# Sixteen steps of a two-layer graph kernel in straight tables, the loop from the seventeenth, and score rows spread from the scores themselves

### What is the reference?

```python
def _L0_gnn_ref(x, A_shape, w, a):
    y = x @ w
    s = y @ a
    A = jnp.tanh((s[..., :, None] + s[..., None, :]) / 8.0) * 8.0
    A = jnp.where(A >= 0, A, 0.1 * A)
    A = jnp.exp(A) * A_shape
    A = A / jnp.sum(A, axis=-1, keepdims=True)
    A = A * jnp.sum(A_shape, axis=-1, keepdims=True)
    return A @ x @ w

def _L1_gnn_ref(X, A, Wv, bv, aw, ab, Wk, bk):
    Xw = X @ Wv + bv
    sj, si = Xw @ aw[:d, 0], Xw @ aw[d:, 0]
    e = jax.nn.leaky_relu(sj[:, None, :] + si[:, :, None] + ab[0], negative_slope=0.2)
    alpha = A * jnp.exp(e)
    transition = alpha / (jnp.sum(alpha, axis=-1, keepdims=True) + 1e-12)
    H, Xk = 0, X
    for k in range(3):
        H = H + Xk @ Wk[k] + bk[k]
        Xk = jnp.einsum('bij,bjd->bid', transition, Xk)
    return jax.nn.relu(H)

# x, adj: 32 graphs of 256 x 256, float32
x = _layernorm(x + _L0_gnn_ref(x, adj, w, a))
return _layernorm(x + _L1_gnn_ref(x, adj, Wv, bv, aw, ab, Wk, bk))
```

### Which lines change?

`FIRST`, the step with which the loop begins, goes from 8 to 16; steps 8 to 15 get straight tables with orders of their own on all engines, and the loop runs twice instead of three times. The tables of the start and of the end are reordered too. `embed` still takes the full-precision form for steps 0 to 7 (`FULL`) and the split one from step 8. For the spreads on TensorE, the scores, broadcast along the free axis, are now the stationary operand and the identity the moving one; ScalarE's diagonals and their tiles are gone. SyncE now sends the first layer's score rows of steps 4 and 5 alone (`send_s0`), and `turn` has waits of its own in the straight part. Not shown below: the rest of the tables of TensorE and SyncE, all of those of ScalarE and GpSimd, and most of VectorE's; `spread_s1` changes as `spread_s0` does.

```diff
 P = 128
 SLOTS = 4
 RING = 8
-FIRST = 8
+FIRST = 16
+FULL = 8
 TURNED = 2
...
-            with eng.Fori(1, BLOCKS + 1) as q:
+            with eng.Fori(FIRST // RING, B // RING) as q:
                 for u in range(RING):
                     for step, back in steps:
-                        step(Graph(q, u + FIRST - RING, back))
+                        step(Graph(q, u, back))
...
 
                 done(sp, low_ready, g)
+                for weighed in (weighed2, weighed1, weighed0):
+                    first(sp, weighed, g, -SLOTS)
                 sp.sem_inc(turn_begun, 1)
...
-                      (next_rows, 4), (next_rows, 5), (next_x, 4), (next_xT, 6), (next_adj, 4), (next_rows, 6),
-                      (next_xT, 7), (send_s0, 4), (next_x, 5)))
+                      (next_rows, 4), (next_xT, 6), (next_rows, 5), (next_adj, 4), (next_rows, 6), (next_x, 4),
+                      (next_xT, 7), (send_s0, 4), (spread_pair, 4), (send_s0, 5), (next_xT, 8), (next_xT, 9),
+                      (next_adj, 5), (turn, 2), (spread_pair, 5), (next_rows, 7), (turn, 3), (next_adj, 6),
...
+                      (spread_pair, 11), (next_xT, 15), (send_pair, 12), (next_rows, 14), (turn, 9)))
...
             def embed(g, bank_sem=h_ready, ahead=-3):
 
-                if isinstance(g.number, int):
+                full = isinstance(g.number, int) and g.number < FULL
+                if full:
                     landed(pe, xT_landed, g)
                 else:
-                    done(pe, xT_low_ready, g, -FIRST)
+                    done(pe, xT_low_ready, g, -FULL)
                 freed(pe, g, bank_sem, ahead)
...
             def spread_s0(g, bank_sem, ahead=0):
-                pe.wait_ge(diagonal0_ready, g.number + 1)
-                freed(pe, g, bank_sem, ahead)
-                for t in range(T):
-                    last = nc.tensor.matmul(s0_banks[g.number][:, t:N:T], ones[:, :], diagonal0[:, g.number, t, :],
+                done(pe, s0_ready, g)
+                freed(pe, g, bank_sem, ahead)
+                for t in range(T):
+                    last = nc.tensor.matmul(s0_banks[g.number][:, t:N:T], scores[:, g.slot, 2, t:t + 1].to_broadcast([P, P]), identity32[:, :],
                                             start=True, stop=True)
                 last.then_inc(row0_spread, 1)
...
             straight(((embed, 0, None), (embed, 1, None), (spread_s0, 0, None), (embed, 2, y_kept, -2),
-                      (spread_s0, 1, None), (weigh_v, 0, None), (embed, 3, y_kept, -2), (attend0, 0),
-                      (turn_top, 0, tanh0, 0), (spread_s0, 2, None), (attend0, 1), (spread_top, 0, top_scaled, 0),
-                      (embed, 4, h_ready, -4), (spread_s0, 3, v_kept, -3), (attend0, 2), (embed, 5),
+                      (spread_s0, 1, None), (weigh_v, 0, None), (spread_s0, 2, None), (embed, 3, y_kept, -2),
+                      (attend0, 0), (spread_s0, 3, v_kept, -3), (turn_top, 0, tanh0, 0), (attend0, 1),
+                      (embed, 4, h_ready, -4), (spread_top, 0, top_scaled, 0), (attend0, 2), (embed, 5),
                       (turn_first, 0, tanh0, 2), (attend0, 3), (need_W10, None), (weights0, 0, tanh0, 1),
                       (turn_first, 1, XT_kept, -1), (need_W2, None), (weights2, 0, h_ready, 1), (embed, 6),
-                      (weights1, 0, XT_kept, 1), (weights2, 1, G_kept, -1), (spread_s1, 0, up_ready, 0),
-                      (weights1, 1), (attend0, 4), (weights2, 2, G_kept, -1), (weights1, 2), (spread_s1, 1, z1, -1),
-                      (hop1, 0), (embed, 7), (hop2, 0, tanh0, 3), (weights2, 3), (attend0, 5), (need_w_parts, None)))
+                      (spread_s1, 0, up_ready, 0), (weights2, 1, G_kept, -1), (weights1, 0, XT_kept, 1),
+                      (weights0, 1), (attend0, 4), (weights2, 2, G_kept, -1), (spread_s1, 1, z1, -1), (weights1, 1),
+                      (hop1, 0), (embed, 7), (weights2, 3), (weights1, 2), (attend0, 5), (weights0, 2), (hop1, 1),
+                      (need_w_parts, None), (embed, 8), (weights1, 3), (weights2, 4), (hop2, 0, tanh0, 3),
+                      (attend0, 6), (hop2, 1), (hop1, 2), (embed, 9), (weights0, 3), (attend0, 7), (weights1, 4),
+                      (weights2, 5), (embed, 10), (hop1, 3), (hop2, 2), (weights2, 6), (weights0, 4), (attend0, 8),
...
+                      (hop2, 7), (embed, 15), (hop1, 8), (weights1, 10), (weights0, 8), (hop2, 8), (weights2, 11),
+                      (attend0, 13)))
...
-                      (hop1, -3), (weights1, -2), (spread_s1, -1, z1, -1), (hop1, -2, U_ready, -1), (hop2, -3),
-                      (weights1, -1), (hop1, -1, U_ready, -1), (hop2, -2), (weights0, -1), (hop2_halves, -1)), B)
...
+                      (weights2, -1), (hop2, -4), (hop1, -3), (spread_s1, -1, z1, -1), (weights0, -1),
+                      (hop1, -2, U_ready, -1), (hop2, -3), (weights1, -1), (hop1, -1, U_ready, -1), (hop2, -2),
+                      (hop2_halves, -1)), B)
...
-            def make_diagonal(target, column, ready):
-                act.wait_ge(id_step, 8)
-                for t in range(T):
-                    last = nc.scalar.activation(target[:, t, :], identity32[:, :], ACT.Copy, scale=column[:, t:t + 1])
-                last.then_inc(ready, 1)
...
-                      (moments1, -3), (add_V1, -1), (residual1, -2), (relu_add, -2), (keep_V0, -1), (stats1, -2),
...
+                      (stats1, -4), (keep_V0, -1), (add_V1, -2), (residual1, -3), (moments1, -4), (relu_add, -3),
+                      (stats1, -3), (add_V1, -1), (moments1, -3), (residual1, -2), (relu_add, -2), (stats1, -2),
                       (moments1, -2), (last_rows, -1)), B)
```

More of the change, by code:

```diff
@@ L34, in graph_layers_kernel @@
     C = D // P
-    assert N == D == 2 * P and K == 3 and (B - RING) % RING == 0
-    BLOCKS = (B - RING) // RING
+    assert N == D == 2 * P and K == 3 and B % RING == FIRST % RING == 0
     pair_row = nc.dram_tensor("pair_row", [B, 2, N], F32, kind="Internal").ap()
@@ L88, in graph_layers_kernel @@
                         (W[:, 0], 0, 2 * D + 2, 3 * D + 2))
-        diagonal0 = sb("diagonal0", [P, 4, T, P])
-        diagonal1 = sb("diagonal1", [P, 6, T, P])
         xT_in = sb("xT_in", [P, SLOTS, C, N])
@@ L188, in graph_layers_kernel @@
         negated0, negated1 = sem("negated0"), sem("negated1")
-        diagonal0_ready, row0_spread = sem("diagonal0_ready"), sem("row0_spread")
-        diagonal1_ready, row1_spread = sem("diagonal1_ready"), sem("row1_spread")
+        row0_spread, row1_spread = sem("row0_spread"), sem("row1_spread")
         block = ctx.enter_context(nc.Block())
@@ new lines, in _ @@
+                      (next_adj, 5), (turn, 2), (spread_pair, 5), (next_rows, 7), (turn, 3), (next_adj, 6),
+                      (next_x, 5), (send_pair, 6), (next_x, 6), (next_adj, 7), (spread_pair, 6), (send_pair, 7),
+                      (next_x, 7), (turn, 4), (next_rows, 8), (next_adj, 8), (next_xT, 10), (next_rows, 9),
+                      (spread_pair, 7), (next_rows, 10), (next_adj, 9), (next_x, 8), (send_pair, 8), (next_xT, 11),
+                      (next_xT, 12), (turn, 5), (next_adj, 10), (spread_pair, 8), (next_rows, 11), (turn, 6),
@@ L330, in _ @@
+                      (next_xT, 13), (send_pair, 9), (next_adj, 11), (spread_pair, 9), (send_pair, 10), (next_x, 9),
+                      (next_xT, 14), (turn, 7), (next_rows, 12), (next_rows, 13), (spread_pair, 10), (next_x, 10),
+                      (next_adj, 12), (next_x, 11), (send_pair, 11), (turn, 8), (next_x, 12), (next_x, 13),
+                      (spread_pair, 11), (next_xT, 15), (send_pair, 12), (next_rows, 14), (turn, 9)))
             steady(sp, ((next_rows, 1), (spread_pair, 4), (turn, 6), (send_pair, 3), (next_xT, 0), (next_x, 2),
@@ L331, in _ @@
                         (next_adj, 3)))
[L332 to L335, removed]
+            straight(((spread_pair, -4), (next_adj, -3), (next_rows, -1), (turn, -6), (next_adj, -2), (send_pair, -3),
+                      (spread_pair, -3), (turn, -5), (send_pair, -2), (spread_pair, -2), (next_adj, -1), (turn, -4),
+                      (next_x, -2), (send_pair, -1), (spread_pair, -1), (next_x, -1), (turn, -3), (turn, -2),
+                      (turn, -1), (store_halves, -1)), B)
@@ L458, in spread_s1 @@
             def spread_s1(g, bank_sem, ahead=0):
-                n = s1_index[g.number]
-                pe.wait_ge(diagonal1_ready, n + 1)
+                done(pe, s1_ready, g)
                 freed(pe, g, bank_sem, ahead)
                 for t in range(T):
-                    last = nc.tensor.matmul(s1_banks[g.number][:, t:N:T], ones[:, :], diagonal1[:, n, t, :],
+                    last = nc.tensor.matmul(s1_banks[g.number][:, t:N:T], scores[:, g.slot, 1, t:t + 1].to_broadcast([P, P]), identity32[:, :],
                                             start=True, stop=True)
@@ L518, in _ @@
```

(126 more changed lines are left out.)

### What does the profiler show before the change?

One profiled execution on the slowest core, in us unless ns is written; L12 is line 12 of the kernel. 1 busy time (PEld: TensorE's weight loads), 2 busy tenths in 40 slices (PEclk: granted clock), 3 DMA queues, 4 the chain that ended last, 5 costly groups with the idle time before them and its releaser, 6 DMA issues.

```text
span 372.8 us, 8072 instructions
## 1 busy us (share of the span) xinstructions
PE 358.3 (96%) x2377; PEld 315.7 (85%) x2377; DVE 304.4 (82%) x893; ACT 276.8 (74%) x628; POOL 214.6 (58%) x363
## 2 busy tenths in 40 slices
PE   8987998999999999999999999999999999999992
PEld 8866877888888888888888888888888888888881
DVE  1488358888889988889889988889889988878785
ACT  1878947878778678788778687887868777777462
POOL 1245516677666577676646676766656664544533
PEclk9999999999999999999999999999999999999997
DMA  7993294666656756567565556766555645312022
GB/s 197 386 340 67 48 228 114 195 192 194 195 169 161 187 120 178 179 193 197 193 173 139 151 140 194 200 190 188 178 171 155 152 142 114 59 29 58 28 77 94
DMA packets 68581, 59.32 MB, mean 159 GB/s; under 512 B 42832, under 2 KB 44496, under 8 KB 68560
## 3 DMA queue, kind: packets, MB, share of 16 engines
q1 hardware_dynamic: 62320, 49.36, 48.5%
q10 hardware_dynamic: 6240, 9.71, 7.3%
HBM read 42.73 MB, written 8.45 MB: 137 GB/s over the span
## 4 chain that ended last, share of the span: by engine, by line
PE 86%; DMA 3%; DVE 3%; ACT 3%; SPq 1%; POOL 1%; issue 1%; ACTq 0%; POOLq 0%
PE p L381 21%; PE pX L426 15%; PE pU L436 14%; PE pY L371 13%; PE pX L381 11%; PE pY L358 9%; DMA ab_all<-in_ab 2%; DMA pair_all<-pair_row 2%; PE pY L350 1%; SPq L266 1%; ACT E L555 1%; ACT Wh L665 1%; ACT X L563 1%; PE pX L371 1%; DVE top L813 1%
## 5 line engine op out<-in xcount | busy, mean ns | idle before, releaser
L381 PE MATMUL p<-Wh,XT 128*128 128x256 f16 x512 | 93.9, 272 | 0.0
L770 POOL TENSOR_TENSOR E<-E,adj_in 128x512 f32<-128x512 f32 x32 | 41.3, 1290 | 67.2 <-ACT E L569 67.2
L381 PE MATMUL p<-Wl,XT 128*128 128x256 f16 x256 | 69.5, 271 | 0.0
L371 PE MATMUL pY<-y,E 128*128 128x257 f32 x248 | 59.6, 382 | 2.4 <-ACT y L633 1.8
L426 PE MATMUL pX<-G,E 128*128 128x257 f32 x256 | 61.0, 381 | 0.0
L436 PE MATMUL pU<-U,E 128*128 128x256 f32 x248 | 58.6, 379 | 0.0
L645 ACT ACTIVATE res<-H,shift,rstd 128x256 f32<-128x256 f32 x62 | 33.8, 592 | 32.4 <-POOL shift L730 32.4
L774 POOL TENSOR_TENSOR E<-E,adj_in 128x512 f32<-128x512 f32 x32 | 46.0, 1439 | 19.7 <-ACT E L596 19.7
L381 PEld LDWEIGHTS p<-Wh,XT 128*128 128x128 f16 x512 | 49.5, 97 | 7.1 <-issue 0.2
L371 PEld LDWEIGHTS pY<-y,E 128*128 128x128 f32 x248 | 46.2, 196 | 7.9 <-POOL E L770 2.6
L426 PEld LDWEIGHTS pX<-G,E 128*128 128x128 f32 x256 | 48.0, 196 | 4.5
(11 more groups left out here) (126 smaller groups left out, 768.3 us busy)
## 6 DMA issues: line engine op xcount, KB each, us to landing
xT_in<-in_xT SPq DMA_DIRECT2D x32, 256.0 KB, 5.8
adj_rows<-in_adj SPq DMA_DIRECT2D x32, 256.0 KB, 6.4
adj_in<-in_adjT SPq DMA_DIRECT2D x32, 256.0 KB, 6.2
x_in<-in_x SPq DMA_DIRECT2D x32, 256.0 KB, 6.0
result<-res ACTq DMA_DIRECT2D x31, 256.0 KB, 2.8
pair_all<-pair_row SPq DMA_DIRECT2D x28, 256.0 KB, 4.9
W<-in_Wk ACTq DMA_DIRECT2D x1, 768.0 KB, 12.3
XT<-X SPq DMA_TRANSPOSE x30, 2.8
```

Of the source, the lines that this page charges most:

```text
L371: last = nc.tensor.matmul(bank[:, t, 0:D + 1], E0[:, g.slot, j, t:N:T], y[:, g.slot, j, :], start=(j == 0), stop=(j == T - 1))
L381: last = nc.tensor.matmul(bank[:, t, 0:hi - lo], XT[:, g.slot, xp, t, c, :], wp[:, c, lo:hi], start=(n == 0), stop=(n == 3 * C - 1))
L770: nc.gpsimd.tensor_tensor(E0[:, g.slot], E0[:, g.slot], adj_in[:, g.place], ALU.mult).then_inc(E0_ready, 1)
```

### What were the times without the change?

| | |
|---|---|
| time, median of 3 runs | 373.18 us (372.35 to 373.21) |
| the profiled execution | 374.83 us, its span 372.8 us |
| busy in the span | TensorE 358.3 us, VectorE 304.4, ScalarE 276.8, GpSimd 214.6 |
| TensorE busy, 0 to 60 us | 8.76, 9.24, 7.72, 9.49, 10.00 and 7.79 us of 10 each |
| TensorE busy, 80 to 300 us | 20.00 of 20 us in each stretch |
| TensorE busy, 300 to 360 us | 10.00 of 10 us in each stretch |
| TensorE busy, 360 to 373 us | 5.42 of 13 us, granted clock 0.79 (1.00 before) |
| VectorE busy, 100 to 120 us | 18.12 of 20 us |
| ScalarE busy, 20 to 40 us | 8.88 and 8.95 us of 10 |

### Did it help?

The edit cost 1.0% of the run time.

The kernel after takes 376.27 us, the median of 5 executions (375.46 to 377.45); the kernel before, beside it, 372.92 us (371.74 to 373.21). The ratio is 1.0103, with a 95% interval of 1.0074 to 1.0132: slower by 1%, where 371.2 us had been forecast. The profiled execution of after took 375.46 us, its shortest, with a span of 373.4 us; TensorE is busy for 357.7 us of it.

What follows compares the result with a forecast made beforehand. The span was taken as TensorE's work plus its gaps, busy for 358.3 of 372.8 us. A gain of 2.6 us at the start less 0.65 us at the end, about 2 us, gave 371.2 us, range 368.8 to 374.0.

Steps and rivals of the forecast that it cites:

- The gains read from the first profile (2.6 us): Start: three TensorE gaps go (diagonal 0.4 us, score row 1.3 us, turn 0.9 us), about 2.6 us in all.
- 0.4 us for the first spread's diagonal: Start: ScalarE's diagonals go, and with them the 0.4 us for which the first spread waited.
- 0.9 us for a turn: Start: the turn of step 3, queued behind ScalarE's wait for step 5's score row, no longer costs 0.9 us.
- 1.3 us behind a late score row: Start: step 5's score row goes out earlier, so TensorE's 1.3 us wait for the ScalarE activation behind it goes.
- the rest of the start would stay as it was: Start: the change acts on three gaps; the 1.8 us before the sixth embedding stays, nothing counted for it.
- The 1.8 us before the embedding of step 5: Start, sixth embedding: 1.8 us stays, as it follows attend0 of step 2 through the same bank in both orders.
- only the start and the end could move: Whole span: TensorE does the same products, without gaps between 80 and 360 us; only start and last dozen can move.
- the strongest counter-case: Steps 8 to 15: TensorE waits once or twice for VectorE, early 2.6 us lost, tail loss remains: 374.5 us; slower 0.18.
- the early gain: Start: the 2.6 us forecast from three removed gaps, which the counter-case has given back in steps 8 to 15.
- A loss of 0.65 us: End: last weights0 moves before last whole hop2, VectorE starts 1.31 us later; keep_V0, 0.66 us, leaves the path; net about 0.65.

### Why was the prediction wrong, point by point?

The main cause of the measured outcome: the new orders of the tables make TensorE, which does the same products, wait in steps where it had not waited. By the traces that costs about 1.7 us up to the loop and 0.9 us at the end. With the old orders in the new code, straight steps 8 to 15, shorter loop and new spreads included, the kernel took 372.53 us, ratio to before 1.0002 (0.9987 to 1.0017). About a third of the loss lies in the end: with the old end tables alone the kernel took 375.14 us instead of 376.27. That is 1.1 us of 3.35; the five executions of after spread over 2 us, but the traces give the same share, 0.9 us of 2.6. The rest lies ahead of the loop. Where it arises shows in the times at which TensorE begins the same piece in three traces (us; the profile of before is a second one, of an execution of 372.69 us):

| TensorE begins | before | old orders, new code | after |
|---|---|---|---|
| attend0 of step 3 | 31.91 | 32.24 | 32.83 |
| attend0 of step 5 | 55.28 | 55.11 | 54.79 |
| embedding of step 16, the loop's first after | 146.79 | 146.46 | 148.49 |
| embedding of step 31, in the loop's last turn | 306.21 | 305.88 | 307.93 |
| end of the span | 370.8 | 370.4 | 373.4 |

**The gains read from the first profile (2.6 us): the step that failed first, a term sized too large.** It summed 0.4 us for the first spread's diagonal, 0.9 us for a turn and 1.3 us behind a late score row. The profile they came from belongs to an execution of 374.83 us, against 372.35 to 373.21 us of the three timed. In the profile of an execution of 372.69 us, TensorE does not wait for the diagonal or the turn, and 0.8 us stands where 1.3 stood. The change does remove those waits, but some 0.8 us was to be had. Ahead of them nothing is won or lost: TensorE begins attend0 of step 2 at 25.22 us in that second profile and at 25.18 us in the kernel after.

**That the rest of the start would stay as it was: a new wait ate the gain.** The 1.8 us before the embedding of step 5 did stay (1.69 us). But before attend0 of step 3 TensorE waits 1.55 us in the kernel after, 0.51 us before. VectorE, in the kernel after, from 29.7 us on, with GpSimd's one operation that overlaps:

```profile
30.03 1.27 POOL L786 TENSOR_TENSOR E<-E,adj_in 128x512 f32<-128x512 f32 x1
30.07 1.78 DVE L870 SCALAR_TENSOR_TENSOR Wl<-W,up,Wh 128x512 f16<-128x512 f32 x1
...
31.77 0.21 DVE L870 SCALAR_TENSOR_TENSOR Wl<-v,up,Wh 128x4 f16<-128x4 f32 x1
31.91 0.15 DVE L1010 TENSOR_SCALAR scores<-pY 128x2 f32<-128x2 f32 x1
...
32.09 0.60 ACT L637 ACTIVATE y<-pY 128x512 f32<-128x512 f32 x1 [1.37 <-DVE scores L1010]
```

The new table puts the low parts of W2 ahead of the score column of step 5. The embedding (28.85 us, 1.98 us long) had ended by about 30.8 us, but the column waited in VectorE's queue until 31.91 us, ScalarE copied y only then, and TensorE stood. That operation on W took 1.78 us here, beside GpSimd's product, which had started 0.04 us earlier. In the kernel before the same operation on the same shape, with no long GpSimd operation beside it, took 0.72 us:

```profile
32.00 0.72 DVE L847 SCALAR_TENSOR_TENSOR Wl<-W,up,Wh 128x512 f16<-128x512 f32 x1
```

The Trainium skill, "SBUF — State Buffer", section "Who interferes with whom", says that a VectorE instruction with two SBUF inputs contends with a GpSimd instruction that reads SBUF, and its section "SBUF: two separate sides" that the one that starts first blocks the other for its whole length. The trace agrees: GpSimd's 1.27 us are unstretched, and VectorE's end comes 0.55 us after GpSimd's, a little less than the 0.72 us that the operation takes by itself. With the two operations of VectorE turned round, the same operation began 0.83 us later and again ended 0.55 us after GpSimd's:

```profile
29.97 1.27 POOL L786 TENSOR_TENSOR E<-E,adj_in 128x512 f32<-128x512 f32 x1
30.81 0.16 DVE L1010 TENSOR_SCALAR scores<-pY 128x2 f32<-128x2 f32 x1 [0.73 <-PE pY L359]
30.90 0.89 DVE L870 SCALAR_TENSOR_TENSOR Wl<-W,up,Wh 128x512 f16<-128x512 f32 x1
```

So the place ahead of the score column had not made the weights ready earlier. TensorE's wait was 0.53 us with this order, and attend0 of step 3 began 1.08 us earlier; 0.32 us came back at once as a wait for the weights, and 0.58 us were left at the embedding of step 16.

At attend0 of step 5 the two kernels are level: after is there 0.49 us earlier, with 0.42 us less work behind it (weights0 of step 1, 1.31 us, is done and hop2 of step 0, 1.73 us, is not).

**That only the start and the end could move: this step failed too, and the strongest counter-case came true in part.** That case had been that new orders make TensorE wait once or twice for VectorE in steps 8 to 15 and so give the early gain back, put at 374.5 us. Waits did come there, but of the three that the profile lists only one is for VectorE, the longest is for GpSimd, and the early gain had been lost before. From attend0 of step 5 to the embedding of step 16 the kernel before takes 91.51 us, and with the 0.42 us, 91.93 us for the same work; the kernel after takes 93.70 us, 1.77 us more. Of these, 1.21 us are the idle times listed at 74, 133 and 145 us (0.68, 0.30 and 0.23).

The rest is in such waits too, for a wait costs more than the idle time that is listed for it. In the profile a product begins before the one ahead of it is shown as ended. Here is attend0 behind a product with the weights in the kernel after, without a wait, with a short one and with the one at 74 us (start, us):

```profile
104.67 0.27 PE L390 MATMUL p<-Wh,XT 128*128 128x256 f16 x1
104.78 1.91 PE L380 MATMUL pY<-y,E 128*128 128x257 f32 x8
...
96.82 0.27 PE L390 MATMUL pX<-Wh,XT 128*128 128x258 f16 x1
97.12 1.98 PE L380 MATMUL pY<-y,E 128*128 128x257 f32 x8
...
73.30 0.27 PE L390 MATMUL p<-Wh,XT 128*128 128x256 f16 x1
74.25 2.01 PE L380 MATMUL pY<-y,E 128*128 128x257 f32 x8 [0.68 <-POOL E L786]
```

From start to start it is 0.11, 0.30 and 0.95 us, and the eight products then take 1.91, 1.98 and 2.01 us. So the wait listed as 0.68 us costs about 0.95, and at 97 us some 0.27 us go where no wait is listed. Counted so, the waits at 133 and 145 us cost 0.54 and 0.50 us. Together that is about 2.25 us. The kernel before loses some 0.48 us in its own stretch: 0.38 at attend0 of step 6, where no wait is listed, and 0.10 by slower products after its wait at attend0 of step 5. The difference is the whole 1.77 us, and no part of it is left for a change in which products follow each other. For the wait at 74 us an exchange of order of one piece on VectorE and one on GpSimd removed it, and TensorE came 0.57 us earlier to the loop; about 0.34 us came back ahead of the embedding that follows at 78 us.

**The end: the sign right, the size a little low, the mechanism too narrow.** A loss of 0.65 us was forecast: 1.31 us from the last weights0 standing earlier, less 0.66 us by which the path behind the last whole hop2 gets shorter. From the embedding of step 31 to the end of the span the trace shows 64.59 us before and 65.47 after, a loss of about 0.9 us, and with the old end tables 64.51 us. Both terms fit it: that hop2 begins 53.62 us behind that embedding instead of 52.23, which is 1.39 us later, and from there to the end it is 0.5 us less. But that the one move causes the delay did not hold: with the last weights0 and its keep_V0 alone put back, hop2 began only 0.06 us earlier and the kernel took 376.24 us. There the 1.06 us wait for VectorE ahead of the last halves became one of 1.01 us for VectorE ahead of the next-to-last hop1. In the old end two weight products of 1.31 us stand late (weights1 of the next-to-last step and weights0 of the last), one ahead of each of these pieces, and cover VectorE's work; the new end made the first of them early, so one of the two places is bare wherever the other goes. This last reading fits the two waits and the old end, which has neither; it was not tested by moving weights1 alone.

**What stays open.** The spans of the two profiles differ by 2.6 us (373.4 and 370.8), the medians of the times by 3.35 us. The profiled execution of after was its shortest: its five spans run from 373.4 to 374.5 us (median 374.1, against 370.8 of 19 executions of before), so the difference is inside the span, but where the longer ones wait was not profiled. Of the end, moving weights1 alone was not tried.

### What carries over to other kernels?

Before counting a wait as gain, compare the time of the profiled execution with the timed ones: when it is longer, part of its waits may be that execution's own, above all those behind a DMA in a crowded start. When the lead engine is full, a new order has no gain left to find in the steady part and every chance to lose there; a queue in program order makes each piece ahead of a needed one a possible wait. Taking one wait out of a tight order can shift it, as it did here at three places: judge such a move by when the lead engine reaches a later mark, not by the wait that vanished.

### What did the runs show of the hardware that was not expected?

The same VectorE operation took 1.78 us instead of 0.72 us when a GpSimd operation of 1.27 us had begun 0.04 us before it. An idle time of TensorE listed as 0.68 us delayed its work by about 0.95 us, because without the wait the next product would have begun 0.16 us before the shown end of the last one, and because the eight products after the wait took 2.01 us instead of 1.91. At another place 0.27 us were lost with no wait listed.
